# A channel mix with group norm: one engine issues every load of pass 2

## The diff under test

SP now issues all loads of pass 2, and ScalarE none. A row load covers one unit (128 KB) and not two, and `mixed_in`'s lower half is four slots with a semaphore each; the load of unit k+4 is issued once unit k has been mixed. The strips are no longer issued together: for a pair block, 12 of the 16 channels of block p+2 go out in units 4 to 7 of block p, three behind the rows of each unit, and the last four in units 0 and 1 of block p+1. The memory used is the same.

```diff
+SLOTS_IN = 4
+ROW_LEAD = SLOTS_IN
+STRIPS_AT = {0: range(12, 14), 1: range(14, 16)}
+STRIPS_NEXT_AT = {k: range(3 * (k - 4), 3 * (k - 3)) for k in range(4, UNITS)}
...
-        def load_rows(eng, at_block, kk, rr, diag):
-            eng.dma_start(piece_side(mixed_flat, LOWER, kk, rr, diag),
-                          direct_dram(x_m, at_block, kk, rr, diag)).then_inc(direct_loaded[kk % 2], 16)
+        def load_rows(eng, at_block, k, rr, diag):
+            r, s = at_block
+            c0 = first_col(diag, k // 2)
+            rows = x_m[:, bass.ds(r * M_BLOCK + k * M_UNIT, M_UNIT), rr, bass.ds(s * B + c0, B - c0)]
+            lo = unit_cols(k)
+            slot = mixed_flat[LOWER + rr:LOWER + H:Q, lo:lo + UNIT].rearrange("p (m s) -> p m s", s=B)
+            eng.dma_start(slot[:, :, c0:], rows).then_inc(direct_loaded[k % SLOTS_IN], 16)
...
-                sp.wait_ge(turned_ready, p * UNITS + UNITS)
-                load_strips(then, par, diag)
+            def block_loads(p, par, diag=False, next_diag=False, then_diag=False, left=3):
+                here = place(sp, p, diag)
+                following = place(sp, p + 1, next_diag) if left > 1 else None
+                then = place(sp, p + 2, then_diag) if left > 2 else None
+                unit_mixed = [value(p * UNITS + (k + 1)) for k in range(UNITS)]
+                for k in range(UNITS if left > 1 else UNITS - ROW_LEAD):
+                    sp.wait_ge(mixed, unit_mixed[k])
+                    for rr in range(Q):
+                        if k + ROW_LEAD < UNITS:
+                            load_rows(sp, here, k + ROW_LEAD, rr, diag)
+                        else:
+                            load_rows(sp, following, k + ROW_LEAD - UNITS, rr, next_diag)
+                    if k in STRIPS_AT and left > 1:
+                        load_strips(following, 1 - par, next_diag, STRIPS_AT[k])
+                    if k in STRIPS_NEXT_AT and left > 2:
+                        if k == min(STRIPS_NEXT_AT):
+                            sp.wait_ge(turned_ready, unit_mixed[UNITS - 1])
+                        load_strips(then, par, then_diag, STRIPS_NEXT_AT[k])
...
-                    if k % 2 == 1 and (k < 4 or not last):
-                        for rr in range(Q):
-                            if k < 4:
-                                load_rows(act, here, k // 2 + 2, rr, diag)
-                            else:
-                                load_rows(act, following, k // 2 - 2, rr, next_diag)
...
-                    if k % 2 == 0:
-                        pe.wait_ge(direct_loaded[(k // 2) % 2], p * (2 * PIECE_DMAS) + (k // 4 + 1) * PIECE_DMAS)
+                    pe.wait_ge(direct_loaded[k % SLOTS_IN], p * (2 * PIECE_DMAS) + (k // SLOTS_IN + 1) * PIECE_DMAS)
```

More of the change, by code:

```diff
@@ L198, in program @@
         turned_loaded = [sem(f"turned_loaded{k}") for k in range(2)]
-        direct_loaded = [sem(f"direct_loaded{k}") for k in range(2)]
+        direct_loaded = [sem(f"direct_loaded{k}") for k in range(SLOTS_IN)]
         turned_ready, mixed, evacuated, taken = sem("turned_ready"), sem("mixed"), sem("evacuated"), sem("taken")
@@ L319, in _, with load_strips @@
                     load_tile(c, g)
-            def load_strips(at_block, par, diag):
+            def load_strips(at_block, par, diag, part=range(C)):
                 if not diag:
-                    for c in range(C):
+                    for c in part:
                         sp.dma_start(channel_side(UPPER, par, c), channel_dram(x, at_block, c)).then_inc(turned_loaded[par], 16)
                     return
-                for b in range(SB):
+                for n in part:
+                    b, h = n // 2, n % 2
                     w = strip_width(diag, b, 1)
-                    for h in range(2):
-                        sp.dma_start(strip_side(UPPER, par, b, h, w), turned_dram(x, at_block, b, h, w)).then_inc(turned_loaded[par], 16)
+                    sp.dma_start(strip_side(UPPER, par, b, h, w), turned_dram(x, at_block, b, h, w)).then_inc(turned_loaded[par], 16)
             first = block_of(0, False)
@@ L333, in _ @@
             sp.wait_ge(sums_kept, ROUNDS)
-            for kk in range(2):
+            for k in range(ROW_LEAD):
                 for rr in range(Q):
-                    load_rows(sp, first, kk, rr, False)
+                    load_rows(sp, first, k, rr, False)
             sp.wait_ge(tables_summed, 1)
             sp.wait_ge(along_ready, 4)
-            load_strips(block_of(1, False), 1, False)
-            def strips_after(p, par, diag=False):
-                then = place(sp, p + 2, diag)
-                sp.wait_ge(turned_ready, p * UNITS + UNITS)
-                load_strips(then, par, diag)
@@ L347, in _, with value @@
-            with sp.Fori(0, PAIR_BLOCKS // 2 - 1) as i:
[L348 to L352, removed]
+            load_strips(block_of(1, False), 1, False, range(STRIPS_AT[0][0]))
+            def value(n):
+                return n if isinstance(n, int) else sp.snap(sp.to_reg(n))
+            def block_loads(p, par, diag=False, next_diag=False, then_diag=False, left=3):
[16 more added lines that the diff above has]
+                        load_strips(then, par, then_diag, STRIPS_NEXT_AT[k])
@@ new lines, in _ @@
+            with sp.Fori(0, PAIR_BLOCKS // 2 - 1) as i:
+                block_loads(i * 2, 0)
+                block_loads(i * 2 + 1, 1)
+            block_loads(PAIR_BLOCKS - 2, 0, then_diag=True)
+            block_loads(PAIR_BLOCKS - 1, 1, next_diag=True, then_diag=True)
+            with sp.Fori(PAIR_BLOCKS // 2, BLOCKS // 2 - 1) as i:
+                block_loads(i * 2, 0, True, True, True)
+                block_loads(i * 2 + 1, 1, True, True, True)
+            block_loads(BLOCKS - 2, 0, True, True, left=2)
@@ L355, in _ @@
+            block_loads(BLOCKS - 1, 1, True, left=1)
         @block.gpsimd
@@ L467, in evacuate_block @@
                 first_diag = isinstance(p, int) and p == PAIR_BLOCKS
-                here = place(act, p, diag)
-                following = None if last else place(act, p + 1, next_diag)
                 act.wait_ge(bias_ready, p * 2 + 2)
```

## What the kernel has to compute

```python
for i, blocks in enumerate(PARTITIONS):          # 15 partitions of {i0, i1, o0, o1}
    Yi = _basis_apply(X, weights[i], blocks, eye_n, ones_n)   # e.g. 'bcij,co->boij', 'bcij,co->boji', 'bcij,co->boi...'
    Y = Yi if Y is None else Y + Yi
return Y + jnp.sum(bias)
...
x = x + _L0_conv_ref(_gn(x), L0_conv_weights, L0_conv_bias)
```

## The kernel as it stood

| what | value |
|---|---|
| median of three runs | 3516.32 us |
| the profiled execution's own time | 3521.93 us |
| its span | 3520.2 us |
| busy in the span: PE / DVE / ACT / POOL | 1923.8 / 1705.9 / 1254.9 / 569.8 us |
| moved by the DMA queues | 815.22 MB, mean 232 GB/s |
| the chain that ended last | DMA 57%, PE 19%, ACT 9%, ScalarE's queue 8% |

### Profiler output for the unedited kernel

One profiled execution on the slowest core, in us unless ns is written; L12 is line 12 of the kernel. 1 busy time (PEld: TensorE's weight loads), 2 busy tenths in 40 slices (PEclk: granted clock), 3 DMA queues, 4 the chain that ended last, 5 costly groups with the idle time before them and its releaser, 6 DMA issues.

```text
span 3520.2 us, 26778 instructions
## 1 busy us (share of the span) xinstructions
PE 1923.8 (55%) x5594; PEld 705.8 (20%) x5594; DVE 1705.9 (48%) x2150; ACT 1254.9 (36%) x2840; POOL 569.8 (16%) x996
## 2 busy tenths in 40 slices
PE   6666666755455554555555555555455555534443
PEld 0000000222222221222222222222122222322222
DVE  7777777544444454434444444445444444332332
ACT  5666566433223232323223232333232232322332
POOL 0000000012222222222222222222222222010001
PEclk6666666677777777777777777777777777666766
DMA  9999999799999999999999999999999999787787
GB/s 407 421 421 422 421 421 421 204 190 208 191 216 196 215 185 222 199 205 208 200 195 209 221 200 215 206 233 193 220 186 195 214 193 223 136 150 143 125 129 102
DMA packets 462584, 815.22 MB, mean 232 GB/s; under 512 B 66062, under 2 KB 369166, under 8 KB 429710
## 3 DMA queue, kind: packets, MB, share of 16 engines
q0 software_dynamic: 76288, 247.53, 35.4%
q1 hardware_dynamic: 195856, 409.30, 34.3%
q10 hardware_dynamic: 190334, 157.36, 23.4%
HBM read 545.59 MB, written 268.44 MB: 231 GB/s over the span
## 4 chain that ended last, share of the span: by engine, by line
DMA 57%; PE 19%; ACT 9%; ACTq 8%; issue 6%; DVE 0%; SPq 0%; POOLq 0%; POOL 0%; DVEq 0%
DMA mixed_in<-in_x 42%; PE psum L584 15%; DMA turned<-in_x 10%; ACTq L285 6%; ACT mixed_in L427 5%; DMA out<-result 5%; ACT result L497 3%; PE psum L590 3%; ACTq L281 1%; ACT mixed_in L422 0%; ACTq L412 0%; PE psum L567 0%; PE psum L565 0%; ACTq L408 0%; PE psum L561 0%
## 5 line engine op out<-in xcount | busy, mean ns | idle before, releaser
L584 PE MATMUL psum<-mixed_in,mix 128*128 128x512 f32 (+3 forms) x2304 | 1249.8, 698 | 1336.1 <-DMA mixed_in<-in_x 1121.7
L497 ACT ACTIVATE result<-psum,per_row_now 128x256 f32<-128x256 f32 (+3 forms) x2304 | 830.4, 471 | 1806.0 <-issue 871.9
L779 DVE STREAM_TRANSPOSE turned<-result 64x2048 f32<-64x2048 f32 x224 | 515.9, 2303 | 1144.5 <-ACT result L497 1124.2
L584 PEld LDWEIGHTS psum<-mixed_in,mix 128*128 128x128 f32 x2304 | 532.1, 243 | 1941.3 <-issue 1660.7
L680 DVE STREAM_TRANSPOSE mixed_in<-turned 64x2048 f32<-64x2048 f32 (+3 forms) x288 | 613.1, 2129 | 95.8 <-DMA turned<-in_x 88.3
L281 POOL DMA_DIRECT2D out<-result x448 | 252.4, 564 | 2392.5 <-ACT result L497 2369.5
L530 PE MATMUL psum<-turned,result 128*32 128x512 f32 x2048 | 426.4, 921 | 214.9 <-DMA turned<-in_x 214.9
L634 DVE BATCH_NORM_STATS2 result<-turned 128x6 f32<-128x512 f32 x640 | 394.8, 680 | 0.0
L590 PE MATMUL psum<-along_now,spread 96*128 96x512 bf16 (+3 forms) x1152 | 280.5, 367 | 0.0
L359 POOL DMA_DIRECT2D out<-turned x448 | 261.2, 584 | 71.1 <-issue 50.9
L422 ACT ACTIVATE mixed_in<-turned 128x2048 bf16<-128x2048 f32 x96 | 183.3, 1910 | 229.7 <-DMA turned<-in_x 229.7
(11 more groups left out here) (96 smaller groups left out, 152.4 us busy)
## 6 DMA issues: line engine op xcount, KB each, us to landing
turned<-in_x SPq DMA_DIRECT2D x256, 1024.0 KB, 14.2
turned<-in_x SPq DMA_DIRECT2D x480, 256.0 KB, 22.6
mixed_in<-in_x ACTq DMA_DIRECT2D x472, 256.0 KB, 16.6
out<-result POOLq DMA_DIRECT2D x448, 256.0 KB, 14.3
out<-turned POOLq DMA_DIRECT2D x448, 256.0 KB, 17.1
out<-result ACTq DMA_DIRECT2D x32, 256.0 KB, 9.4
turned<-in_x SPq DMA_DIRECT2D x32, 192.0 KB, 12.2
mixed_in<-in_x ACTq DMA_DIRECT2D x32, 192.0 KB, 14.1
```

What stands on the lines that cost most here:

```text
L497: one = nc.scalar.activation(result[:, lo + c0:lo + B], banks[:, m, c0:], ACT.Identity, bias=per_row_now[:, par, k * M_UNIT + m:k * M_UNIT ...
L584: nc.tensor.matmul(banks[j], mix[:, :], mixed_flat[:, lo:lo + BANK].rearrange("p (m s) -> p m s", s=B)[:, :, c0:], start=True, stop=False, ...
L779: return v.transpose(unit_strips(LOWER, par, k, 0), unit_side(result, LOWER, k, 0).rearrange("p m (b s) -> p m b s", s=32))
```

## Forecast, written ahead of the run

The prediction took the DMA engines to set the pace in the pair blocks, with only their idle time recoverable: 38 + 36 = 74 us, less about 10 us for small loads, so 3516 - 64 = about 3450 us, range 3340 to 3560 us.

## Measured

Change in run time: +10.0%.

The changed kernel took 3871.53 us (median of ten runs, 3846.9 to 3898.55) where the kernel before took 3517.55 us (median of ten, 3499.28 to 3541.02). The ratio is 1.0997, with a 95% interval of 1.095 to 1.1044. The profiled execution has a span of 3860.3 us, against 3520.2 us before: 340 us more. In the changed kernel line 294 is the row load, line 332 the load of a strip of a pair block, lines 603 and 609 the two matmuls of a unit and line 517 the evacuation.

What follows compares the result with a forecast made beforehand.

Steps and rivals of the forecast that it cites:

- the gain in the pair blocks and the diagonal blocks: Pairs and last stretch: a third of the DMA engines' idle time, 115 us and 109 us, is recovered, 38 + 36 us.
- a gain of 36 us: Last stretch of 520 us, most of the diagonal blocks: a third of 109 us of DMA idle time recovered.
- engines with 5% left to win: Pair blocks: DMA engines not busy for about 5% of 2300 us, 115 us, a third recovered, 38 us.
- its rival: Pair stage: two queues of loads become one, loss of 3%, about 3590 us; slower by over 1% had chance 0.20.
- That rows stand behind strips in one line: Merged load queue: rows queue behind strips, part of the 3% pair-stage loss; slower by over 1% had chance 0.20.
- the 4 MB of strips: Pair blocks: the burst of strips competes with row loads for the engines; the change ends this; no separate size.
- That taking the issues off ScalarE helps: Pair blocks: ScalarE takes 0.56 us and more per load to issue the next; the change removes this; no separate gain.
- the chain of waits: Pair blocks: TensorE waits 31.34 us for a piece, mixes for 5.79 us, then ScalarE issues, 0.56 us and more per load.
- That three units of time for each unit's rows are worth something, and the small loads little: Row loads: three units of time to land instead of two for a pair, no separate gain; small loads cost about 10 us.
- the 10 us that the forecast took off: Row loads: twice as many make more small packets and completions, a cost of about 10 us.
- theory D: Added during the experiments, not in the prediction: one queue keeps too few loads in flight, 5 to 9; two keep twice as many.

## Afterwards

### Why the prediction was wrong

The forecast was 3450 us with a range of 3340 to 3560 us; the kernel took 3871.53 us where it had taken 3517.55 us, a ratio of 1.0997. The outcome lay on the other side and outside the range.

**Where the change acts.** The prediction placed the gain in the pair blocks and the diagonal blocks, by the DMA engines' idle time. The pairs did decide, but downwards: 207 GB/s became 180 GB/s, about 11 us more for each of the 28 blocks, 312 us of the 340. The rest, 28 us, came from the first diagonal block on, where the prediction had a gain of 36 us. There the DMA share did rise, from 0.79 to 0.89 in the last 520 us, but the rate stayed at 130 and 132 GB/s.

**The step that failed: the sum took the DMA engines' rate while busy as given, so that only their idle time could change, and it put the loss of a queue at nothing.** The prediction read a DMA share of 0.94 to 0.96 as engines with 5% left to win. The share is time covered by packets, and the bytes in that time changed: 0.96 for 207 GB/s before and 0.93 for 180 GB/s after. It was 0.98 for 227 GB/s when the row loads stayed one unit (128 KB) each and the strips dealt out, but ScalarE issued the rows again. Per unit of share that is 216, 194 and 232 GB/s. So it was no ceiling: with two queues the same loads took 3329.92 us, 5.4% under the kernel before.

**The main cause, which the prediction had as its rival and priced too low.** The loads that SP issues are packets of q1, and those that ScalarE issues of q10: the stage of transfers alone in which SP issued everything had 53,759 packets in q1 and none in q10 (10 to 330 us), the one with the rows on ScalarE 26,112 and 25,048 (331 to 600 us). The change put all loads of pass 2 into SP's queue, q1: over the whole execution it had 195,856 packets before and 359,568 after. The prediction named this merging, in which reads get a smaller part beside the stores, and gave it a loss of 3% of the pair stage, about 3590 us. Three pairs of kernels that differ only in who issues the row loads, SP or ScalarE, show its price:

- With the row loads of the kernel before moved to SP's queue and nothing else changed, it took 4208.8 us, 20% more.
- With two units to a row load (256 KB) and the strips dealt out, it took 3505.66 us with two queues and 3815.48 us with one, 9% more.
- With one unit to a row load and the strips dealt out, it took 3329.92 us with two queues and, as the changed kernel, 3871.53 us with one, 16% more.

With the same line of loads cut into two halves, on two queues, the ratio to the kernel before was 0.9506.

The packets show how the smaller part comes about. In 20 us of the changed kernel with both kinds of transfer under way, the stores' queue moved 750 packets and the loads' 749; in 10 us of the kernel before, each of the three queues moved 480. Four in five of the stores' packets held 4096 bytes (601 of 750 and 383 of 480), over nine in ten of the loads' 1024 (687 of 749, 904 of 960), and the rest 4. So the loads got 35 GB/s from one queue and 92 GB/s from two. In longer stretches of transfers alone with stores beside them, one queue of loads moved 54 GB/s and two moved 90 GB/s, while loads and stores together moved 216 and 228 GB/s. What follows in the kernel is a swing: loads crawl while stores run (1.62 MB beside 3.87 MB in 35 us), TensorE runs out of rows (up to 32.8 us at a time), no results are left to store (38.63 us in one gap), and the loads then run without stores, at 138 GB/s. In 31% of the bins of 2 us stores took under 5% of the packet time, where before it was 15%. The price was too low because no row stood behind it; the trace of the kernel before already held such stretches with as many packets for one queue as for another, 480 each from 1020 to 1030 us.

**That rows stand behind strips in one line.** This was part of the same rival, and it is real but second. With one queue, strips in a burst gave a ratio of 1.1962 and dealt-out strips 1.087; with two queues dealing them out alone gave 0.9967, no difference that can be told. Two lines that both kept strips between the rows lost nothing. So the 4 MB of strips, which the prediction counted among the things that hold rows up and wanted out of their way, cost nothing that can be told as a burst while rows had a queue of their own.

**That taking the issues off ScalarE helps.** The prediction read the chain of waits as if TensorE waited 31.34 us for a piece and ScalarE's issues then took 0.56 us each and more. The 31.34 us are the time from a load's issue to its landing; TensorE mixed two units in it, after 10.29 us and before 12.98 us of idle time, and its longest wait for rows in the whole kernel before was 26.4 us:

```profile
1548.16 5.84 PE L584 MATMUL psum<-mixed_in,mix 128*128 128x512 f32 x8 [10.29 <-DMA mixed_in<-in_x]
...
1572.15 5.79 PE L584 MATMUL psum<-mixed_in,mix 128*128 128x512 f32 x8 [12.98 <-DMA mixed_in<-in_x]
```

ScalarE's issues did leave the path, but SP's took their place, at 54% of the chain: 218 of the 1152 row loads took over 2 us to issue. SP waited only 75.5 us for a mixed unit in all of pass 2. In the fastest variant ScalarE issues twice as many row loads as in the kernel before, and they hold it three times as long (453 against 151 of 800 us).

**That three units of time for each unit's rows are worth something, and the small loads little.** This held, but only with two queues: there row loads of one unit instead of two gave 0.9464 / 0.9967 = 0.95, about 175 us, more than the whole forecast. With one queue the kernel with two units to a load had a ratio of 1.087 and that with one unit 1.0997. No run shows by itself the 10 us that the forecast took off for more small packets and completions; the pages count 66,062 packets under 512 B before and 75,278 after the change.

**What stays open.** One part of the changed kernel's time is not from the queue's part beside the stores. At each of the 12 returns of SP's loop over the pairs SP stood still for 6 to 13 us, 117 us in all, in nothing that the profile shows as a wait. The one-queue kernel with 256 KB row loads and dealt-out strips has at most 0.26 us there and is still 9% slower than its twin with two queues, so the main cause does not hang on it. How much of the 340 us it explains, and whether it is why small row loads gained nothing with one queue, was not tested. Neither was theory D's limit on the loads that one queue keeps in flight. When SP began one of its 693 issues of over 1 us in pass 2 of the changed kernel, 3 to 14 of its loads were in flight, 5 to 9 in 621 of them; no run shows what that number costs. Without stores the second queue gave only 1.13 to 1.20 times the rate, so that such a limit alone does not make the 1.7 times beside stores.

### What to carry to other kernels

Where loads of small packets run beside stores of larger ones, count the queues that have loads in them before merging two: here the second was worth 1.7 times the load rate beside stores, and its loss cost 9, 16 and 20% of three kernels. To price such a merge beforehand, find a stretch of the trace in which all queues have work, and count packets and bytes by queue. Keep two queues first; the order within a queue mattered only where there was one. A DMA share is time covered by packets, and more bytes can still fit into one near 1: here 0.96 went with 207 GB/s and 0.98 with 227. Compare GB/s per share between stretches or variants before taking it as a bound.

### What the runs showed of the hardware

- In two windows with transfers of every queue under way the queues moved equal numbers of packets, though most of a store's held 4096 bytes and most of a load's 1024: 480, 480 and 480 in the kernel before (1020 to 1030 us), 750 and 749 in the changed one (1620 to 1640 us).
- Alone, with packets of 1024 bytes (49,152 of 53,759 in the stage with one queue), one queue moved 157 GB/s and two 178 GB/s (188 GB/s while both had work). In pass 1 of the kernel before (100 to 600 us) one queue moved 421 GB/s, where 25,695 of its 28,906 packets held 8192 bytes. The DMA share was 0.91 and 0.85 in the two stages of small packets: the faster one shows the lower share.
- Which engine issued was not a matter of issue time alone in these runs. It also changed the part that loads got beside stores: 54 GB/s with all loads in SP's queue, 90 GB/s with the rows in ScalarE's.
- The issue of a row load took between 0.55 and 14.38 us in the changed kernel. SP computes nothing, and its loads did not come earlier for it: TensorE waited 1390.3 us for rows, where it had waited 1121.7 us.
- SP's long loop over two blocks, with 96 loads in it, stood still for 6 to 13 us at each return while the DMA queues were busy. The loop with 64 loads, in the two one-queue kernels with 256 KB row loads, took at most 0.26 us there. The reason stays open.
